# Two residual convolutions on one core: a different split of the first units' work, a different load order, and one statistics pass at another step

## The chip, the cores and the metric

The kernel runs on one core of a Trainium2 chip. The metric is the device time of one execution in microseconds (us). The kernel before takes 1325.9 us, the median of three runs from 1325.75 to 1326.11 us. Lower is better. Everything is float32.

## The reference, cut to what matters

The input `x` has 32 images, 384 channels and 56 x 56 pixels. Two layers follow each other, each with its group norm (12 channels to a group, no learned scale) and a residual add:

```python
def _gn(v, G=32, eps=1e-5):
    m = jnp.mean(g, axis=(2, 3, 4), keepdims=True)      # one group of 12 channels of one image
    s = jnp.var(g, axis=(2, 3, 4), keepdims=True)
    return ((g - m) / jnp.sqrt(s + eps)).reshape(v.shape)

x = x + conv0(_gn(x) + pe)    # depthwise, circular over the height: 56 taps, plus a bias
x = x + conv1(_gn(x))         # depthwise, 3 x 3, padding 1
```

## The kernel before

One **unit** is one group of 12 channels and 16 of the 32 images, so there are 64 units. A unit lies in SBUF as a tile `X` of 128 partitions: 56 rows of even columns in the lower half, 56 rows of odd columns in the upper half, with one row of ones in each. The free side holds 12 channels x 16 images x 28 columns. There are six such buffers, and SyncE loads each in six parts.

Both convolutions are matrix products over the height. `layer0(n)` does channel n of the first (its weights `W0` are a 56 x 56 circular matrix, and one row carries bias, position term and mean). The second takes three calls for each channel: `neighbours`, `centre` and `far_neighbours`.

Each group norm goes through these stages:

- **Statistics.** For layer 0 ScalarE takes the first 7 images of a unit (two passes each with an accumulator, L489 and L490) and VectorE takes the other 9 (`bn_stats`, L250). For layer 1 ScalarE takes all 16 (L493).
- **Sums.** `squares` on ScalarE (L499), then small matmuls over the partitions into the PSUM tile `sums` (L391 to L419).
- **Scale.** ScalarE reads the mean (`NEG`, L507) and its square (`MSQ`, L515), VectorE forms the variance (L270 to L276), ScalarE clamps it and takes the root (`STD`, L519 and L521), and VectorE takes the reciprocal (`SCALE`, L284).
- **Normalising into `XN`.** GpSimd makes `SHIFT` (L593) and takes 14 of the 16 images (L597), ScalarE the last two (L527). There are three `XN` buffers.

The order on each engine is written out by hand and nothing moves it. The program runs through **phases** v of twelve **steps** i. In phase v TensorE does layer 0 of unit v, and the second convolution runs 30 channels behind it (`LAG`). VectorE adds the results to `X` (L292 for layer 0, L301 for layer 1, two channels at once at even steps), and the same queue takes the statistics of unit v+2 in three thirds, at steps 6 and 8 and at step 0 of the next phase. `centre(q)` waits until the pair of channels four before it has been added, since it writes the same PSUM bank.

For each group of channels (two units) there is also a **constant row** of `W0`: TensorE computes it (L433), ScalarE copies it to `ROWS` (L537), four tiny DMAs put it in its place (L544 on ScalarE's queue for the first two groups, L193 on SyncE's for the rest), and VectorE sums the whole of `W0` (`sum_w0`, L264) in odd phases at step 7. `GAIN` is what layer 0 added to the row of ones. A DMA moves it (L200), VectorE sums it (L259) into a tile `GAINS`, and the mean of layer 1 comes from it.

Of the kernel before, what the change touches and what calls it, by code (L numbers as in the profile page):

```python
# [5 lines left out]
SIDE = 64  # L6
H = 56
# [23 lines left out]
STAT_IMAGES = (7, NB)  # L31
POOL_IMAGES = 14
# [18 lines left out]
def residual_convs(nc, x_h, w0_h, w1_h, marks_h, out_h):  # L51
    with ExitStack() as ctx:
# [11 lines left out]
        W0 = [sb(f"W0_{k}", [128, CG, OUT + 1]) for k in range(2)]  # L64
# [5 lines left out]
        GAINS = [sb(f"GAINS{k}", [SIDE, NB]) for k in range(3)]  # L70
# [43 lines left out]
        xn_act = [sem(f"xn{l}_act") for l in range(2)]  # L114

# [14 lines left out]
        PHASES = range(-3, UNITS + 4)  # L130

# [3 lines left out]
        def rows_group(v):  # L135
# [8 lines left out]
                     if exists(u) for b in range(STAT_IMAGES[l])]  # L144
        act_count = {(l, u): k + 1 for k, (l, u, b) in enumerate(act_order) if b == STAT_IMAGES[l] - 1}
        norm_order = [(l, u) for v in PHASES for l, u in ((0, v + 1), (1, v - 1)) if exists(u)]
        norm_place = {lu: k for k, lu in enumerate(norm_order)}

# [11 lines left out]
        def _(sp):  # L160
# [80 lines left out]
        def _(dve):  # L241
            def statistics(u, third):
                n = NB - STAT_IMAGES[0]
                for b in range(STAT_IMAGES[0] + n * third // 3, STAT_IMAGES[0] + n * (third + 1) // 3):
                    if b == STAT_IMAGES[0]:
                        dve.wait_ge(x_loaded[u % NX], 16 * PARTS * (u // NX + 1))
                        if u >= 2:
                            for s in range(2):
                                dve.wait_ge(sums_done[0][s], u - 1)
                    last = nc.vector.bn_stats(ST0[u % 2][:, b].rearrange("p a s -> p (a s)"), X[u % NX][:, :, b, :])  # L250
                if third == 2:
                    last.then_inc(dve_stats, 1)

            def sum_gain(u):
                dve.wait_ge(gain_moved, 16 * (u + 1))
                if u >= 3:
                    for s in range(2):
                        dve.wait_ge(sums_done[1][s], u - 2)
                nc.vector.tensor_reduce(out=GAINS[u % 3][0:2 * CG], in_=GAIN[:], axis=mybir.AxisListType.X, op=ALU.add  # L259
                                        ).then_inc(gain_summed, 1)  # L260

            def sum_w0(g):
                dve.wait_ge(rows_placed[g % 2], 64 * (g // 2 + 1))
                nc.vector.tensor_reduce(out=W0[g % 2][:, :, ONE], in_=W0[g % 2][:, :, 0:H], axis=mybir.AxisListType.X,  # L264
# [20 lines left out]

            def add_conv0(n):
# [15 lines left out]

            for bank in conv1:
                nc.vector.memset(bank[:], 0.0).then_inc(psum_cleared, 1)
            nc.vector.memset(conv0[:], 0.0).then_inc(psum_cleared, 1)
            nc.vector.memset(sums[:], 0.0).then_inc(psum_cleared, 1)
            dve.wait_ge(st_cleared, 2)
            dve.wait_ge(gains_filled, 3)

            for v in PHASES:  # L310
                for i in range(CG):
# [9 lines left out]
                    if i == 7 and rows_group(v - 1) is not None:  # L321
# [342 lines left out]
```

## Time and profile before

| | |
|---|---|
| median of three runs | 1325.9 us |
| the profiled execution | 1324.68 us |
| its span | 1322.9 us |
| TensorE (PE) busy | 1270.2 us, 96% |
| ScalarE (ACT) busy | 1172.4 us, 89% |
| VectorE (DVE) busy | 1128.6 us, 85% |
| GpSimd (POOL) busy | 1105.0 us, 84% |
| DMA, mean | 304 GB/s |
| TensorE busy from 0 to 80 us | 32.5 us |
| TensorE busy from 200 to 1200 us | 1000 us |

The span is the stretch from the first to the last instruction that the profiler records. What the profiled execution has over its span, 1.8 us, lies around it. Busy shares are averages over the whole span: the two last lines show that TensorE's idle time is nearly all in the first 80 us. A busy TensorE need not be at its peak, since its matmuls overlap in the array and their ends are modelled.

### The profile page before, as it was taken

How to read it: one execution, taken by the hardware profiler on the slowest of the kernel's cores; microseconds unless marked ns; L12 is line 12 of the kernel's file. 1: busy time of each engine (PE TensorE's matmuls, PEld its weight loads, DVE VectorE, ACT ScalarE, POOL GpSimd, SP SyncE). 2: the span in 40 equal slices, each digit the busy share in tenths (PEclk: the TensorE clock that was granted, in tenths of full speed). 3: DMA queues.
4: the chain of work that ended last, by engine and by line, in shares of the span. 5: the costliest groups of instructions: out<-in, count | busy, mean ns of one | idle time of the engine just before them, and what ended most of it. 6: DMA issues, size and time to landing. Idle time of an engine off the chain costs nothing.

```text
span 1322.9 us, 42045 instructions
## 1 busy us (share of the span) xinstructions
PE 1270.2 (96%) x14848; PEld 703.1 (53%) x14848; DVE 1128.6 (85%) x1892; ACT 1172.4 (89%) x4770; POOL 1105.0 (84%) x1929
## 2 busy tenths in 40 slices
PE   0689999999999999999999999999999999999998
PEld 0235555555555555555555555555555555555555
DVE  3579989988998988899898899889889989988853
ACT  5699999999999999999999999999999999999740
POOL 1499889889888988988888898898889889888842
PEclk9999999999999999999999999999999999999999
DMA  9529999999999999999999999999999999998533
GB/s 377 211 99 323 310 323 325 328 330 324 322 314 331 318 329 331 330 305 329 326 327 327 328 327 315 321 323 330 325 327 326 310 329 325 327 328 307 186 144 154
DMA packets 123362, 402.49 MB, mean 304 GB/s; under 512 B 15120, under 2 KB 16656, under 8 KB 123152
## 3 DMA queue, kind: packets, MB, share of 16 engines
q1 hardware_dynamic: 123056, 399.79, 86.4%
q8 instruction: 118, 1.93, 0.6%
q14 instruction: 92, 0.75, 0.2%
q10 hardware_dynamic: 96, 0.01, 0.0%
HBM read 220.65 MB, written 176.16 MB: 300 GB/s over the span
## 4 chain that ended last, share of the span: by engine, by line
PE 93%; POOL 3%; ACT 1%; DVE 1%; issue 1%; DMA 1%; ACTq 0%; SPq 0%; DVEq 0%; POOLq 0%
PE conv L355 24%; PE conv L376 23%; PE conv L347 22%; PE conv L363 19%; POOL XN L597 3%; PE sums L433 1%; DMA X<-x 1%; PE sums L400 0%; ACTq L544 0%; PE sums L411 0%; PE sums L393 0%; ACT SKIP L493 0%; ACT SKIP L490 0%; PE sums L391 0%; PE sums L408 0%
## 5 line engine op out<-in xcount | busy, mean ns | idle before, releaser
L597 POOL TENSOR_SCALAR XN<-X,NEG,SCALE 128x336 f32<-128x336 f32 x1792 | 1080.8, 621 | 26.3 <-PE conv L363 26.1
L376 PE MATMUL conv<-XN,W 64*57 64x448 f32 x3072 | 721.0, 542 | 21.7 <-POOL XN L597 18.1
L355 PE MATMUL conv<-XN,W 64*56 64x448 f32 x3072 | 734.1, 541 | 0.1
L347 PE MATMUL conv<-XN,W 64*56 64x448 f32 x3072 | 720.0, 540 | 1.9 <-POOL XN L597 1.7
L363 PE MATMUL conv<-XN,W 64*56 64x432 f32 x3072 | 706.9, 527 | 0.0
L301 DVE TENSOR_TENSOR X<-conv,X 128x896 f32<-128x896 f32 x384 | 415.3, 1081 | 88.0 <-PE conv L363 87.7
L493 ACT ACTIVATE SKIP<-X 128x336 bf16<-128x336 f32 x1024 | 477.8, 469 | 2.9 <-issue 2.9
L292 DVE TENSOR_TENSOR X<-conv,X 128x896 f32<-128x896 f32 (+1 forms) x512 | 424.1, 829 | 15.2 <-PE conv L376 15.0
L376 PEld LDWEIGHTS conv<-XN,W 64*57 64x57 f32 x3072 | 201.2, 128 | 176.2 <-issue 136.4
L363 PEld LDWEIGHTS conv<-XN,W 64*56 64x56 f32 x3072 | 214.3, 126 | 98.6 <-issue 58.0
L355 PEld LDWEIGHTS conv<-XN,W 64*56 64x56 f32 x3072 | 207.5, 126 | 95.6 <-PE conv L347 27.1
L250 DVE BATCH_NORM_STATS2 ST<-X 128x6 f32<-128x336 f32 x576 | 251.5, 488 | 5.2 <-DMA X<-x 5.2
L347 PEld LDWEIGHTS conv<-XN,W 64*56 64x56 f32 x3072 | 196.5, 126 | 101.0 <-issue 56.0
L489 ACT ACTIVATE SKIP<-X 128x336 bf16<-128x336 f32 x448 | 209.4, 467 | 0.0
L490 ACT ACTIVATE SKIP<-X 128x336 bf16<-128x336 f32 x448 | 209.3, 467 | 0.0
L493 ACT ACTIVATION_READ_ACCUMULATOR SKIP<-X 128x1 f32 x1024 | 192.6, 188 | 0.0
L527 ACT ACTIVATE XN<-X,SHIFT,SCALE 128x336 f32<-128x336 f32 x256 | 156.6, 660 | 20.1 <-POOL SHIFT L593 17.8
L593 POOL TENSOR_TENSOR SHIFT<-NEG,SCALE 128x2 f32<-128x2 f32 x128 | 24.9, 195 | 166.7 <-DVE SCALE L284 166.7
L490 ACT ACTIVATION_READ_ACCUMULATOR SKIP<-X 128x1 f32 x448 | 83.7, 187 | 0.0
L489 ACT ACTIVATION_READ_ACCUMULATOR SKIP<-X 128x1 f32 x448 | 83.7, 187 | 0.0
L507 ACT ACTIVATE NEG<-sums 128x16 f32<-128x16 f32 x128 | 23.4, 183 | 54.6 <-PE sums L411 29.2
L270 DVE SCALAR_TENSOR_TENSOR PSQ<-sums,MSQ 128x16 f32<-128x16 f32 x64 | 11.2, 175 | 70.8 <-ACT MSQ L515 70.8
(40 smaller groups left out, 577.8 us busy)
## 6 DMA issues: line engine op xcount, KB each, us to landing
X<-x SPq DMA_DIRECT2D x384, 448.0 KB, 5.4
out<-X SPq DMA_DIRECT2D x384, 448.0 KB, 4.2
W<-w SPq DMA_DIRECT2D x32, 1008.0 KB, 8.5
W<-w SPq DMA_DIRECT2D x32, 348.0 KB, 6.1
GAIN<-X SPq DMA_DIRECT2D x64, 42.0 KB
W<-ROWS SPq DMA_DIRECT2D x120, 1.3 KB
W<-ROWS ACTq DMA_DIRECT2D x8, 1.3 KB
MARKS<-marks SPq DMA_DIRECT2D x1, 57.5 KB, 6.6
```

Of the source, the lines that this page charges most:

```text
L250: last = nc.vector.bn_stats(ST0[u % 2][:, b].rearrange("p a s -> p (a s)"), X[u % NX][:, :, b, :])
L292: nc.vector.tensor_tensor(x, conv0[:, n % 3 + 1 - channels:n % 3 + 1, 0:N], x, ALU.add).then_inc(x1_done, 1)
L301: nc.vector.tensor_tensor(x, conv1[pair % 2][:, :, 0:N], x, ALU.add).then_inc(x2_done, 1)
L347: nc.tensor.matmul(conv1[q // 2 % 2][LIVE[s], q % 2, 0:N], W1[u // 2 % 2][PART[s], c, 1, :], normalised(1, u)[PART[s], c].rearrange("p b v ...
L355: nc.tensor.matmul(conv1[q // 2 % 2][LIVE[s], q % 2, 0:N], W1[u // 2 % 2][PART[1 - s], c, 2 - 2 * s, :], normalised(1, u)[PART[1 - s], c]. ...
L363: nc.tensor.matmul(bank[:, :, 1 - s:V - s], W1[u // 2 % 2][PART[1 - s], c, 2 * s, :], normalised(1, u)[PART[1 - s], c, :, s:V - 1 + s], st ...
L376: nc.tensor.matmul(conv0[WIDE[s], n % 3, 0:N], W0[u // 2 % 2][PART[s], c, 0:OUT], normalised(0, u)[PART[s], c].rearrange("p b v -> p (b v) ...
L489: nc.scalar.activation(skip(), x, ACT.Square, accum_out=st[:, b, 0, 0:1])
L490: nc.scalar.activation(skip(), x, ACT.Copy, scale=1.0 / HALF, accum_out=st[:, b, 0, 1:2]).then_inc(act_images, 1)
L493: nc.scalar.activation(skip(), x, ACT.Square, accum_out=ST1[u % 2][:, b:b + 1]).then_inc(act_images, 1)
L527: last = nc.scalar.activation(normalised(l, u)[:, :, b, :], X[u % NX][:, :, b, :], ACT.Identity, bias=SHIFT[l][u % 2][:, b - POOL_IMAGES:b ...
L597: last = nc.gpsimd.tensor_scalar(normalised(l, u)[:, :, b, :], X[u % NX][:, :, b, :], NEG[l][u % 2][:, b:b + 1], SCALE[l][u % 2][:, b:b + ...
```

## The change

The first two units get a split of their own, for units 0 to 4 the images whose statistics ScalarE takes are 4, 4, 4, 2 and 4 instead of 7, and VectorE takes the others. In units 0 and 1, layer 0's normalising is split into images 0 to 5 on GpSimd, 6 to 10 on VectorE and 11 to 15 on ScalarE. ScalarE's order in the first phases is another: the first constant row comes ahead of everything, and the scale of a unit ahead of other statistics. The loads begin with the marks and the first `W0`, and units 4 and 5 are loaded behind two waits for layer 0's results. VectorE clears the small `sums` bank first. In every phase VectorE's statistics come in four parts instead of three, and the first of them, one image of nine, stands at step 3 instead of step 6. The tile `GAINS` is gone: VectorE writes the column sums of `GAIN` into the mean's own tile `NEG`, of which layer 0 now has three.

```diff
-STAT_IMAGES = (7, NB)
-POOL_IMAGES = 14
+ACT_STATS = 7
+STAT_PARTS = (0, 1, 3, 6, 9)
+EARLY_STATS = (4, 4, 4, 2, 4)
+EARLY = 2
+NORM_SPLIT = (14, 14)
+EARLY_SPLIT = {(0, 0): (6, 11), (0, 1): (6, 11)}
...
+            sp.dma_start(MARKS[:], marks_h).then_inc(marks_loaded, 16)
+            load_w0(0)
             for p in range(PARTS):
                 load_x(0, p)
-            sp.dma_start(MARKS[:], marks_h).then_inc(marks_loaded, 16)
-            load_w0(0)
...
-            for u in range(3, NX):
-                for p in range(PARTS):
-                    load_x(u, p)
+            for p in range(PARTS):
+                load_x(3, p)
             move_gain(0)
+            place_rows(1)
+            for p in range(PARTS):
+                load_x(4, p)
             move_gain(1)
+            for p in range(PARTS):
+                load_x(5, p)
...
-                nc.vector.tensor_reduce(out=GAINS[u % 3][0:2 * CG], in_=GAIN[:], ...
+                nc.vector.tensor_reduce(out=negative_mean(0, u)[0:2 * CG], in_=GAIN[:], ...
...
+            def normalise_early(l, u):
+                if (l, u) in EARLY_SPLIT:
+                    wait_buffer(dve, l, u)
+                    dve.wait_ge(scale_ready[l], u + 1)
+                    for b in range(*EARLY_SPLIT[l, u]):
+                        last = nc.vector.tensor_scalar(normalised(l, u)[:, :, b, :], X[u % NX][:, :, b, :],
+                                                       negative_mean(l, u)[:, b:b + 1], SCALE[l][u % 2][:, b:b + 1],
+                                                       ALU.add, ALU.mult)
+                    last.then_inc(xn_dve, 1)
...
                     if i == 0 and exists(v + 1):
-                        statistics(v + 1, 2)
+                        statistics(v + 1, 3)
...
+                    if i == 3 and exists(v + 2):
+                        statistics(v + 2, 0)
                     if i == 3 and exists(v + 1):
                         variance(0, v + 1)
                     if i == 4 and exists(v + 1):
                         scale(0, v + 1)
+                        normalise_early(0, v + 1)
                     if i == 6 and exists(v + 2):
-                        statistics(v + 2, 0)
+                        statistics(v + 2, 1)
                     if i == 8 and exists(v + 2):
-                        statistics(v + 2, 1)
+                        statistics(v + 2, 2)
...
             act.wait_ge(marks_loaded, 16)
+            nc.scalar.activation(STD[0][:, 0:1], TINY, ACT.Sqrt, bias=TINY)
+            copy_rows(0)
+            place_rows(0)
             act.wait_ge(st_cleared, 2)
...
+                if v < EARLY and exists(v + 1):
+                    squares(v + 1)
+                    mean(0, v + 1)
+                    deviation(0, v + 1)
+                    normalise(0, v + 1)
                 if exists(v - 1):
                     statistics(1, v - 1, range(0, 4))
```

VectorE's queue at the start of the program, before, reads as follows. `ST_0` and `ST_1` are the statistics of units 0 and 1, `W_0` is the first group's `W0`.

```order
L306 MEMSET sums 128x512
L250 BN_STATS ST_0<-X 128x6 x9
L270 SCALAR_TENSOR_TENSOR PSQ<-sums,MSQ 128x16
L273 SCALAR_TENSOR_TENSOR VAR<-sums,PSQ 128x16
L284 RECIPROCAL SCALE_0<-STD 128x16
L250 BN_STATS ST_1<-X 128x6 x3
L264 TENSOR_REDUCE W_0<-W_0 128x12
L250 BN_STATS ST_1<-X 128x6 x6
```

And this is the same place now:

```order
L273 BN_STATS ST_0<-X 128x6 x12
L284 TENSOR_REDUCE W_0<-W_0 128x12
L273 BN_STATS ST_1<-X 128x6
L290 SCALAR_TENSOR_TENSOR PSQ<-sums,MSQ 128x16
L293 SCALAR_TENSOR_TENSOR VAR<-sums,PSQ 128x16
L304 RECIPROCAL SCALE_0<-STD 128x16
L311 TENSOR_SCALAR XN<-X,NEG_0,SCALE_0 128x12x28 x5
L273 BN_STATS ST_1<-X 128x6 x11
```

Three more images of unit 0, the sum of `W0` and one image of unit 1 moved ahead of unit 0's variance, and five images of its normalising are new.

ScalarE's queue from the first constant row on, before, behind seven images of statistics:

```order
L537 ACTIVATE ROWS<-sums 128x342
L544 DMA W_0<-ROWS 1x6x57 x4
L499 ACTIVATE ST_0<-ST_0 128x18
L507 ACTIVATE NEG_0<-sums 128x16
```

And now, where these are the queue's first instructions:

```order
L588 ACT_TABLE_LOAD
L588 ACTIVATE STD<-MARKS 128x1
L577 ACTIVATE ROWS<-sums 128x342
L584 DMA W_0<-ROWS 1x6x57 x4
L528 ACTIVATE SKIP,ST_0<-X 128x336
L529 ACTIVATE SKIP,ST_0<-X 128x336
```

The copy and the four DMAs went from behind the statistics of unit 0 to ahead of them, and there is one table load where there were two.

VectorE's queue in an odd phase from step 3 to step 8, before:

```order
L270 SCALAR_TENSOR_TENSOR PSQ<-sums,MSQ 128x16
L273 SCALAR_TENSOR_TENSOR VAR<-sums,PSQ 128x16
L301 TENSOR_TENSOR X<-conv_0,X 128x896
L292 TENSOR_TENSOR X<-conv,X 128x896
L284 RECIPROCAL SCALE_0<-STD 128x16
L292 TENSOR_TENSOR X<-conv,X 128x448
L259 TENSOR_REDUCE GAINS<-GAIN 24x16
L301 TENSOR_TENSOR X<-conv_1,X 128x896
L250 BN_STATS ST_1<-X 128x6 x3
L292 TENSOR_TENSOR X<-conv,X 128x896
L264 TENSOR_REDUCE W_1<-W_1 128x12
L301 TENSOR_TENSOR X<-conv_0,X 128x896
```

The same stretch of the same queue now:

```order
L273 BN_STATS ST_1<-X 128x6
L290 SCALAR_TENSOR_TENSOR PSQ<-sums,MSQ 128x16
L293 SCALAR_TENSOR_TENSOR VAR<-sums,PSQ 128x16
L331 TENSOR_TENSOR X<-conv_0,X 128x896
L322 TENSOR_TENSOR X<-conv,X 128x896
L304 RECIPROCAL SCALE_0<-STD 128x16
L322 TENSOR_TENSOR X<-conv,X 128x448
L279 TENSOR_REDUCE NEG_1<-GAIN 24x16
L331 TENSOR_TENSOR X<-conv_1,X 128x896
L273 BN_STATS ST_1<-X 128x6 x2
L322 TENSOR_TENSOR X<-conv,X 128x896
L284 TENSOR_REDUCE W_1<-W_1 128x12
```

One of three `bn_stats` went from between the two layer-1 adds to ahead of the variance.

## Rows read from the trace of the kernel before

**Rows 1.** The page: busy time, share of the span and instructions of TensorE.

```profile
PE 1270.2 (96%) x14848; PEld 703.1 (53%) x14848; DVE 1128.6 (85%) x1892; ACT 1172.4 (89%) x4770; POOL 1105.0 (84%) x1929
```

**Rows 2.** TensorE's waits before 80 us: total us, times, longest us.

```profile
PE conv L376 <- POOL XN L597: 18.1, 3, 12.0
...
PE sums L433 <- DMA W<-w: 11.5, 1, 11.5
```

**Rows 3.** The chain of waits at the start: start us, us, what.

```profile
3.30 6.99 DMA X<-x
```

**Rows 4.** Timeline to 36 us: start us, us, instruction, [idle before <-releaser].

```profile
10.42 3.79 DVE L250 BATCH_NORM_STATS2 ST<-X 128x6 f32<-128x336 f32 x9 [5.25 <-DMA X<-x]
...
18.20 0.43 ACT L537 ACTIVATE ROWS<-sums 128x342 f32<-128x342 f32 x1
...
18.66 3.38 ACTq L544 DMA_DIRECT2D W<-ROWS  x4
...
22.08 0.23 ACT L499 ACTIVATE ST<-ST 128x18 f32<-128x18 f32 x1 [3.45 <-issue]
...
23.90 0.18 ACT L507 ACTIVATE NEG<-sums 128x16 f32<-128x16 f32 x1 [1.59 <-PE sums L411]
...
25.15 1.28 ACT L521 ACT_TABLE_LOAD   x1
...
27.29 8.44 POOL L597 TENSOR_SCALAR XN<-X,NEG,SCALE 128x336 f32<-128x336 f32 x14
...
31.31 1.21 ACT L527 ACTIVATE XN<-X,SHIFT,SCALE 128x336 f32<-128x336 f32 x2
...
35.79 4.73 PE L376 MATMUL conv<-XN,W 64*57 64x448 f32 x12 [11.99 <-POOL XN L597]
```

**Rows 5.** Timeline from 42 to 79 us, same columns.

```profile
42.07 0.18 ACT L507 ACTIVATE NEG<-sums 128x16 f32<-128x16 f32 x1 [7.57 <-PE sums L411]
...
43.97 0.24 DVE L284 RECIPROCAL SCALE<-STD 128x16 f32<-128x16 f32 x1
...
45.96 1.62 DVE L292 TENSOR_TENSOR X<-conv,X 128x896 f32<-128x896 f32 x2
...
78.94 0.59 PE L347 MATMUL conv<-XN,W 64*56 64x448 f32 x2 [1.69 <-POOL XN L597]
```

**Rows 6.** Timeline of VectorE in an odd phase, from step 3.

```profile
600.34 0.17 DVE L270 SCALAR_TENSOR_TENSOR PSQ<-sums,MSQ 128x16 f32<-128x16 f32 x1 [0.56 <-ACT MSQ L515]
...
601.15 1.09 DVE L301 TENSOR_TENSOR X<-conv,X 128x896 f32<-128x896 f32 x1 [0.43 <-PE conv L363]
...
608.30 1.07 DVE L301 TENSOR_TENSOR X<-conv,X 128x896 f32<-128x896 f32 x1
```

**Rows 7.** Timeline of TensorE, the same odd phase, around step 10.

```profile
607.87 0.57 PE L363 MATMUL conv<-XN,W 64*56 64x432 f32 x2
...
609.42 0.13 PEld L347 LDWEIGHTS conv<-XN,W 64*56 64x56 f32 x2 [0.45 <-DVE X L301]
...
610.22 0.54 PE L376 MATMUL conv<-XN,W 64*57 64x448 f32 x2
...
610.44 0.62 PE L355 MATMUL conv<-XN,W 64*56 64x448 f32 x2
```

**Rows 8.** Timeline of TensorE, the even phase after it.

```profile
627.51 0.57 PE L363 MATMUL conv<-XN,W 64*56 64x432 f32 x2
...
629.17 0.57 PE L376 MATMUL conv<-XN,W 64*57 64x448 f32 x2
...
629.86 0.54 PE L355 MATMUL conv<-XN,W 64*56 64x448 f32 x1
```

**Rows 9.** SyncE's queue at 593 us (last part of a unit) and its landing.

```profile
L163 SPq DMA_DIRECT2D X<-x x1: 473/473/473, 593.0 to 593.0; - x1
...
DMA to landing us min/median/max: 6.7/7.0/7.4
```

**Rows 10.** The same landing at 127 us, the latest of all.

```profile
DMA to landing us min/median/max: 7.9/8.2/8.6
```

More of the change, by code:

```diff
@@ L241, in _, with statistics @@
         def _(dve):
[L242 to L245, printed above, removed]
+            def statistics(u, part):
+                first = stat_images(0, u)
+                n = NB - first
+                for b in range(first + n * STAT_PARTS[part] // 9, first + n * STAT_PARTS[part + 1] // 9):
+                    if b == first:
                         dve.wait_ge(x_loaded[u % NX], 16 * PARTS * (u // NX + 1))
@@ L255, in sum_gain @@
                 dve.wait_ge(gain_moved, 16 * (u + 1))
[L256 to L259, printed above, removed]
+                nc.vector.tensor_reduce(out=negative_mean(0, u)[0:2 * CG], in_=GAIN[:], axis=mybir.AxisListType.X, op=ALU.add
                                         ).then_inc(gain_summed, 1)
@@ L397, in begin_sums @@
                     pe.wait_ge(gain_summed, u + 1)
-                    nc.tensor.matmul(means[1][WIDE[0]], GAIN_AVG[PART[0]], GAINS[u % 3][:], start=True, stop=True)
+                    nc.tensor.matmul(means[1][WIDE[0]], GAIN_AVG[PART[0]], negative_mean(0, u)[PART[0]], start=True, stop=True)
                     for s in range(2):
@@ L418, in end_sums @@
                         if s == 1:
-                            last = nc.tensor.matmul(means[1][WIDE[1]], GAIN_AVG[PART[0]], GAINS[u % 3][:],
+                            last = nc.tensor.matmul(means[1][WIDE[1]], GAIN_AVG[PART[0]], negative_mean(0, u)[PART[0]],
                                                     start=True, stop=True)
@@ L432, in constant_rows @@
                         rows, c, at = PART[1 - t if second else t], t * PAIRS + m, CONST + m * OUT
-                        last = nc.tensor.matmul(sums[BOTH[t], at:at + OUT], W0[g % 2][rows, c, :], W0[g % 2][rows, c, 0:OUT],
+                        last = nc.tensor.matmul(sums[BOTH[t], at:at + OUT], W0[g % 2][rows, c, 1:OUT + 2], W0[g % 2][rows, c, 0:OUT],
                                                 start=True, stop=True)
@@ L504, in mean @@
                     act.wait_ge(sums_done[l][s], u + 1)
-                if u >= 2:
-                    act.wait_ge(xn_pool[l], u - 1)
-                nc.scalar.activation(NEG[l][u % 2][:], means[l], ACT.Copy)
-                if l == 0:
-                    if u >= 3:
-                        for s in range(2):
-                            act.wait_ge(sums_done[1][s], u - 2)
-                    nc.scalar.activation(GAINS[u % 3][SIDE // 2:SIDE // 2 + 1], means[0][SIDE // 2:SIDE // 2 + 1], ACT.Copy)
+                if l == 0 and u >= 3:
+                    for s in range(2):
+                        act.wait_ge(sums_done[1][s], u - 2)
+                if l == 1 and u >= 2:
+                    act.wait_ge(xn_pool[1], u - 1)
+                    if (1, u - 2) in early_count:
+                        act.wait_ge(xn_dve, early_count[1, u - 2])
+                nc.scalar.activation(negative_mean(l, u)[:], means[l], ACT.Copy)
                 if u >= 1:
@@ L562, in _ @@
                     statistics(1, v - 1, range(4, 8))
-                if exists(v + 1):
+                if v >= EARLY and exists(v + 1):
                     mean(0, v + 1)
@@ L585, in _ @@
                 nc.gpsimd.memset(ST0[k][:], 0.0).then_inc(st_cleared, 1)
-            for k in range(3):
-                nc.gpsimd.memset(GAINS[k][:], 1.0).then_inc(gains_filled, 1)
             def normalise(l, u):
```

109 lines of the change are left out of this document (64 added, 45 removed).

## The prediction, made before the changed kernel ran

> **What bounds the kernel now.** I read the page first: TensorE is busy for 96% of the span [rows 1]. The table of waits then says where the rest is: three waits for GpSimd's normalising (18.1 us) and one of 11.5 us for the first loads, all before 80 us; after that the view lists no wait of a matmul [rows 2]. So a change can win in two places: the first 79 us, until the first `centre` at 78.94 us [rows 5], and stretches where TensorE counts as busy but its weight loads wait. For these I looked at the weight loads, whose waits are listed apart. In every odd phase one waits 0.45 us for a VectorE add [rows 7].
>
> **The start, unit 0.** The chain is: the six loads, 6.99 us long [rows 3], seven images of statistics on ScalarE from 11.7 us (X0 landed at 10.4, then a table load of 1.28) to 18.20, which is 0.93 us each, the copy of `ROWS` (0.43) and its DMAs (3.38), and only then `squares` at 22.08 us [rows 4].
>
> - *Loads.* X0 had landed at 10.4 us [rows 4], marks and W0 at 11.5 [rows 2]. They change places, so X0 lands at 11.4.
> - *Constant row.* W0 lands at about 3.3 + 1.1 = 4.4 us. Copy and DMAs take 3.8 us and fit before 11.4, with 3 us left for TensorE's small matmuls. They leave the path.
> - *Statistics.* ScalarE takes 4 x 0.93 = 3.7 us, to 15.1. VectorE's nine took 3.79 us, 0.42 each [rows 4]. Twelve take 5.1 us, to 16.5, and are late now. `squares` starts at 16.5 instead of 22.08: 5.6 us won.
> - *Scale.* The second table load (1.28 us) goes off the path, and with it the copy into `GAINS`, which I take at the 0.2 us of its neighbour [rows 4]. Won: 1.5. VectorE has the sum of W0 and one image of unit 1 ahead of the variance. X1 lands 7 us behind X0, at 18.4 us, so the image is done at 18.8, which is when `MSQ` comes (16.5 + 1.8 to `NEG`, + 0.4). That costs nothing.
> - *Normalising.* GpSimd's 14 images take 8.44 us, 0.60 each; six take 3.6. ScalarE's two take 1.21, so its five take 3.0 [rows 4]. VectorE's five have no row: its image of `bn_stats` (0.42) reads as many elements and is nearest, the lower end is nothing, the upper GpSimd's 0.60. None ends after GpSimd. Won: 8 x 0.60 = 4.8.
>
> The first convolution starts 5.6 + 1.5 + 4.8 = 11.9 us earlier, at 23.9 instead of 35.79.
>
> **The start, units 1 and 2.** From the first convolution to unit 1's `NEG` are 6.3 us and to its `SCALE` another 1.9 [rows 4, 5], less the 0.2 of the copy. Both stay, since VectorE is done with unit 1's statistics at 20.1 + 5 x 0.42 + 11 x 0.42 = 26.8 us, before TensorE reaches the sums. `SCALE` of unit 1 is at 31.9 us.
> From there VectorE is the bound. Ahead of unit 2's sums its queue holds 5 images of normalising (2.1 us), 11 of statistics (4.6) and the adds of channels 5 to 11, two pairs of 1.6 us and one short one of 0.5 (3.7) [rows 5]. That gives 32.1 + 10.4 = 42.5 us. Another add (1.0) lets TensorE reach the sums; these, the variance, an add and the root take 2.7 more. `SCALE` of unit 2 comes at 46.3, and GpSimd's 14 images end at 55.2.
> ScalarE starts layer 1's sixteen images of unit 0 after its two normalised ones, at 47.9 us. At 0.467 us (an image of seven had two such passes) that is 7.5, to 55.4. Sums to `NEG` take 1.3, variance, add and root 1.9, so `SCALE` is at 58.6. GpSimd begins at 59.0 and ends 8.4 us later at 67.4.
> The first `centre` comes at 67.4 instead of 78.94: **11.5 us won**. X4 and X5 now wait for layer 0, but X4 is issued at about 45 and needed at 62, X5 at 60 and needed after 75. A load takes 7 us, so neither is late. Since TensorE is never waited out afterwards, all of this reaches the end.
>
> **The moved pass.** In odd phases VectorE is without a pause from 601.15 us to the add at 608.30 [rows 6], for which `centre` of step 10 waits. One of the three images of statistics between is now gone: 0.42 us earlier. How much of it does TensorE gain? `centre` and `layer0` run in two quarters of the array, the neighbours' matmuls in the other two. In the odd phase the latter go from 607.87 to 610.44, 2.57 us [rows 7]; in the even phase, without the wait, from 627.51 to 629.86, 2.35 us [rows 8]. These quarters lose only 0.22 us, and they have no slack behind it; the next `layer0`, at 610.22 and 629.17, loses 2.35 - 1.66 = 0.69. I take 0.22, with 0 and 0.42 as ends. `sum_w0` and layer-1 adds meet in the 30 odd phases from 3 to 61: 6.6 us won (0 to 12.6).
> The price stands at step 3: the image now waits for its unit's last load three steps sooner. In the odd phase that was issued at 593.0 and had landed at 600.4 [rows 9]; VectorE is free at 599.8 [rows 6]. Image 0.42, variance 0.4: the queue is at the add at 601.2 instead of 601.15. Nothing lost. The latest landing took 8.6 us [rows 10]; the same phase would then add at 602.4, 1.3 us late, of which the array hides what it hid above (0.69 - 0.22, about 0.45). Two of 29 odd phases had 8.6 us, the others 6.4 to 7.8: 2 x 0.8 = 1.6 us lost. In even phases VectorE has over a microsecond free there.
>
> **Sum.** 1324.7 - 11.5 - 6.6 + 1.6 = 1308.2 us for the profiled execution. The median lies 1.2 us above it, so I predict **1309.4 us**.
>
> **A rule against the trace.** The Trainium skill, "VectorE: DVE Perf Modes", section "The perf-mode tier table (the rule you actually need)", says that a float32 `tensor_scalar` in SBUF runs two elements a cycle. No row here shows one. By that page's estimate an image would take 0.24 us, the second five on the path would save 0.9 us, and the sum would be 1308.5.
>
> **Rivals.**
>
> - *A, the wait at step 10 costs all it shows.* The neighbours' quarters catch up and each odd phase gives the whole 0.42: 12.6 instead of 6.6 and nothing lost at step 3, 1325.9 - 11.5 - 12.6 = 1301.8 us. For it: `layer0` behind it is 0.69 us late. Against it: rows 7 and 8.
> - *B, the start alone.* Another bound of the same length stands behind the add at step 10, or late loads eat the gain: 1325.9 - 11.5 = 1314.4. For it: the landings are within 0.1 us of the point where they count.
> - *C, VectorE and GpSimd take turns while both normalise.* Then VectorE's five images (2.1 us by the nearest row) lengthen GpSimd's six, and the first convolution starts 2.1 us later: 1311.5. GpSimd's images keep their 0.60 us beside VectorE's `bn_stats` [rows 4], but that is another kind of instruction. The Trainium skill, "GPSIMD Engine Reference", section "8. Key points", states that both share SBUF interfaces and collide with VectorE's two-port modes.
> - *D, slower: the image at step 3 is late in every odd phase.* VectorE's queue stands until the load has landed, the adds behind it are late, and TensorE waits. To eat the 18.1 us of both gains it takes 0.6 us in each of 30 phases, thus an add 1.05 us late and a landing that took about 8.4 us. At the 8.6 us of rows 10 everywhere the loss is 24 us: 1325.9 - 18.1 + 24 = 1332. Against it: 27 of 29 landed within 7.8.
> - *E, it doesn't do what it says.* The chain through ScalarE's layer-1 images or the constant row's DMAs takes the place of what is removed at the start, and little is won: 1324.
>
> **Chances.** The forecast, with C inside it, has 0.52, A 0.17, B 0.24, D 0.04 and E 0.03. The range reaches from A to a little past B: 1301.5 to 1316. A measurement of this kernel tells 0.2% (2.7 us) from no change. Faster by more than that holds in all but D and E: 0.93; within it 0.03; slower 0.04.
>
> **What would show it.** Right: the first `L415` matmul at about 24 us, the first `centre` at about 67, no table load at unit 0's root, and the wait of `centre` at step 10 gone or below 0.1 us, with units 19.3 us apart instead of 19.4. Wrong: a `centre` later than 70 us (VectorE's queue in units 1 and 2 was priced too low), GpSimd images over 0.60 us in the first 37 us (C), the step-3 image waiting for a load in most odd phases (D), or odd phases as long as before (B).

## The result

The changed kernel takes 1315.0 us, the median of four runs from 1313.22 to 1315.55, beside 1326.0 us for the kernel before on the same chip: a ratio of 0.9914, 95% interval 0.9897 to 0.9931. It is 11.0 us faster where I had forecast 16.5. The time lies inside the range and the direction is right, but all three terms of the sum are off: the start gave less, the moved pass more, and the late loads took more. The last two errors, about 4 us each, nearly cancel, and that the time still lies inside the range is in part luck.

The profiled execution took 1313.22 us and its span is 1311.4 us, 11.5 shorter than before. First TensorE's busy row of the page, which answers to [rows 1]:

```profile
PE 1267.1 (97%) x14848; PEld 723.0 (55%) x14848; DVE 1141.7 (87%) x1921; ACT 1142.6 (87%) x4644; POOL 1102.3 (84%) x1910
```

The timeline of the start (start us, us, instruction, idle before and its releaser) answers to [rows 4] and [rows 5]:

```profile
11.69 5.01 DVE L273 BATCH_NORM_STATS2 ST<-X 128x6 f32<-128x336 f32 x12 [6.53 <-DMA X<-x]
...
16.74 0.24 ACT L538 ACTIVATE ST<-ST 128x24 f32<-128x24 f32 x1 [1.23 <-DVE ST L273]
...
19.93 0.25 DVE L304 RECIPROCAL SCALE<-STD 128x16 f32<-128x16 f32 x1 [0.62 <-ACT STD L560]
20.22 2.69 DVE L311 TENSOR_SCALAR XN<-X,NEG,SCALE 128x336 f32<-128x336 f32 x5
...
20.45 4.16 POOL L644 TENSOR_SCALAR XN<-X,NEG,SCALE 128x336 f32<-128x336 f32 x6
...
24.66 4.73 PE L415 MATMUL conv<-XN,W 64*57 64x448 f32 x12 [6.18 <-POOL XN L644]
...
32.44 0.24 DVE L304 RECIPROCAL SCALE<-STD 128x16 f32<-128x16 f32 x1
...
47.42 0.24 DVE L304 RECIPROCAL SCALE<-STD 128x16 f32<-128x16 f32 x1
...
56.77 0.27 PE L437 MATMUL sums<-NEG,MARKS 64*57 64x16 f32 x1 [6.75 <-ACT SKIP L532]
...
59.14 0.18 ACT L551 ACTIVATE NEG<-sums 128x16 f32<-128x16 f32 x1 [2.42 <-PE sums L458]
...
61.55 0.24 DVE L304 RECIPROCAL SCALE<-STD 128x16 f32<-128x16 f32 x1
...
70.60 1.75 PE L382 MATMUL conv<-XN,W 64*56 64x448 f32 x4 [2.44 <-POOL XN L644]
```

The chain is the forecast one, station by station, and drifts off step by step: first convolution at 24.66 (23.9 forecast), `SCALE` of unit 1 at 32.44 (31.9), of unit 2 at 47.42 (46.3), of layer 1 at 61.55 (58.6), first `centre` at 70.60 (67.4; before 78.94). The start gives 8.3 us, not 11.5.

Something new stands there. These rows are stretches of the changed kernel; the columns are the stretch, its length, busy us of TensorE, its weight loads, VectorE, ScalarE and GpSimd, then TensorE's granted clock, the DMA share and GB/s:

```profile
54.00:57.00 3.00, 0.23 (x5) 0.23 (x6) 0.23 (x1) 2.72 (x12) 2.48 (x5) 0.50 0.05 19
57.00:59.00 2.00, 2.00 (x18) 1.48 (x18) 0.00 (x0) 0.00 (x0) 0.00 (x0) 0.50 0.00 0
71.00:73.00 2.00, 2.00 (x10) 0.86 (x10) 1.14 (x3) 2.00 (x10) 2.00 (x4) 0.50 0.74 289
75.00:77.00 2.00, 2.00 (x26) 1.14 (x21) 1.35 (x2) 0.22 (x2) 2.00 (x4) 1.00 0.00 0
```

The third number from the end of a row is the clock. It stood at its 1.2 GHz level (0.50) from about 54 to 60 us and again at 71 to 73. TensorE had been idle for 6.75 us before the sums at 56.77, and for 2.44 before the `centre` at 70.60. The kernel before had 1.00 in the same stretches:

```profile
54.00:57.00 3.00, 1.63 (x17) 0.50 (x13) 1.62 (x2) 2.44 (x11) 0.00 (x0) 1.00 0.01 4
71.00:73.00 2.00, 1.83 (x10) 0.40 (x6) 1.25 (x3) 2.00 (x7) 2.00 (x5) 1.00 0.58 162
```

Behind the first `centre` the gain shrinks: the same later `centre`, 12.7 us behind the first in the kernel before (91.63 us), comes at 84.97, which is 6.7 us earlier, so 1.7 of the 8.3 are gone.

In the long middle the pass shows. Weight loads that wait for a VectorE add (total us, times, longest us), first before, then after:

```profile
PEld conv L347 <- DVE X L301: 19.7, 61, 0.6
```

```profile
PEld conv L382 <- DVE X L331: 8.3, 43, 0.2
```

The 0.45 us waits of step 10 [rows 7] are gone; what is left are short ones of 0.2. The pace is read from `sum_w0`, which comes once in two units. Before, then after:

```profile
297.36 0.83 DVE L264 TENSOR_REDUCE W<-W 128x12 f32<-128x672 f32 x1
336.13 0.83 DVE L264 TENSOR_REDUCE W<-W 128x12 f32<-128x672 f32 x1
```

```profile
289.22 0.84 DVE L284 TENSOR_REDUCE W<-W 128x12 f32<-128x684 f32 x1
327.64 0.84 DVE L284 TENSOR_REDUCE W<-W 128x12 f32<-128x684 f32 x1
```

Two units take 38.42 us instead of 38.77. But of the 29 such distances in the changed kernel nine are more than 0.1 us longer, up to 39.67, and in eight of these a load is 0.8 us late or more. At its longest, VectorE's image of step 3 waits 1.93 us:

```profile
707.81 0.51 DVE L273 BATCH_NORM_STATS2 ST<-X 128x6 f32<-128x336 f32 x1 [1.93 <-DMA X<-x]
```

The last part of that load in SyncE's queue (its issue, then issue to landing):

```profile
L178 SPq DMA_DIRECT2D X<-x x1: 605/605/605, 699.1 to 699.1; - x1
...
DMA to landing us min/median/max: 8.7/8.7/8.7
```

After 80 us this line waits 26 times for its load, 19.2 us in all, 25 times in an odd phase. Before it never did. Set against the distances of `sum_w0`, these waits have a plain price: one of up to 0.7 us costs next to nothing, and a longer one costs what it has over 0.68 us (a wait of 1.13 makes the two units 0.45 us longer, 1.32 makes 0.66, 1.93 makes 1.25).

The account of the 11.5 us, from `centre` and `sum_w0` in the two traces: first `centre` 8.3 earlier; 1.7 given back behind it; then 5.7 won up to 1204 us; and 0.9 lost at the very end, between the last add and the end of the span (3.7 us before, 4.6 after). The last one goes with the change: the stretch is 4.6 to 4.7 us in all six traces of kernels in which VectorE normalises part of unit 1, and 3.7 in all eight others. Why an edit at 32 us shows at the last store is not known.

### The profile page after: what moved, and what is told of

Same layout as the page of the kernel before. It is cut to its first block, busy times and chain, and to the rows that moved or that the text cites. A ratio compares the mean times of both kernels' runs of the same rounds, so it can differ in the third digit from the quotient of the medians.

```text
span 1311.4 us, 41868 instructions
## 1 busy us (share of the span) xinstructions
PE 1267.1 (97%) x14848; PEld 723.0 (55%) x14848; DVE 1141.7 (87%) x1921; ACT 1142.6 (87%) x4644; POOL 1102.3 (84%) x1910
## 3 DMA queue, kind: packets, MB, share of 16 engines
q8 instruction: 118, 1.93, 0.6%
## 4 chain that ended last, share of the span: by engine, by line
PE 92%; POOL 3%; DMA 2%; DVE 1%; issue 1%; SPq 0%; ACT 0%; DVEq 0%; POOLq 0%; ACTq 0%
PE conv L390 26%; PE conv L415 22%; PE conv L382 21%; PE conv L398 20%; POOL XN L644 3%; DMA X<-x 2%; PE sums L472 1%; DVE X L322 1%; PE sums L439 1%; PE sums L450 0%; SPq L178 0%; PE sums L432 0%; DVE ST L273 0%; PE sums L455 0%; PE sums L447 0%
## 5 line engine op out<-in xcount | busy, mean ns | idle before, releaser
L415 PE MATMUL conv<-XN,W 64*57 64x448 f32 x3072 | 722.8, 543 | 11.5 <-POOL XN L644 6.2
L398 PE MATMUL conv<-XN,W 64*56 64x432 f32 x3072 | 714.8, 527 | 0.0
L532 ACT ACTIVATE SKIP<-X 128x336 bf16<-128x336 f32 x1024 | 478.1, 471 | 0.0
L273 DVE BATCH_NORM_STATS2 ST<-X 128x6 f32<-128x336 f32 x593 | 264.4, 490 | 26.9 <-DMA X<-x 26.8
L398 PEld LDWEIGHTS conv<-XN,W 64*56 64x56 f32 x3072 | 234.8, 127 | 92.3 <-issue 50.9
L390 PEld LDWEIGHTS conv<-XN,W 64*56 64x56 f32 x3072 | 219.3, 126 | 95.1 <-PE conv L382 27.6
L382 PEld LDWEIGHTS conv<-XN,W 64*56 64x56 f32 x3072 | 196.1, 126 | 94.1 <-issue 57.2
L528 ACT ACTIVATE SKIP<-X 128x336 bf16<-128x336 f32 x431 | 201.6, 468 | 4.8 <-DMA X<-x 4.8
L529 ACT ACTIVATE SKIP<-X 128x336 bf16<-128x336 f32 x431 | 201.6, 468 | 0.0
L532 ACT ACTIVATION_READ_ACCUMULATOR SKIP<-X 128x1 f32 x1024 | 194.9, 190 | 0.0
L567 ACT ACTIVATE XN<-X,SHIFT,SCALE 128x336 f32<-128x336 f32 x262 | 160.0, 660 | 24.4 <-POOL SHIFT L640 21.6
L640 POOL TENSOR_TENSOR SHIFT<-NEG,SCALE 128x2 f32<-128x2 f32 (+1 forms) x128 | 25.4, 198 | 160.7 <-DVE SCALE L304 150.4
L529 ACT ACTIVATION_READ_ACCUMULATOR SKIP<-X 128x1 f32 x431 | 80.7, 187 | 0.0
L528 ACT ACTIVATION_READ_ACCUMULATOR SKIP<-X 128x1 f32 x431 | 80.7, 187 | 0.0
L472 PEld LDWEIGHTS sums<-W 64*58 64x58 f32 x768 | 33.0, 132 | 27.0 <-issue 24.7
```

The source lines that it names most:

```text
L382: nc.tensor.matmul(conv1[q // 2 % 2][LIVE[s], q % 2, 0:N], W1[u // 2 % 2][PART[s], c, 1, :], normalised(1, u)[PART[s], c].rearrange("p b v ...
L390: nc.tensor.matmul(conv1[q // 2 % 2][LIVE[s], q % 2, 0:N], W1[u // 2 % 2][PART[1 - s], c, 2 - 2 * s, :], normalised(1, u)[PART[1 - s], c]. ...
L398: nc.tensor.matmul(bank[:, :, 1 - s:V - s], W1[u // 2 % 2][PART[1 - s], c, 2 * s, :], normalised(1, u)[PART[1 - s], c, :, s:V - 1 + s], st ...
L415: nc.tensor.matmul(conv0[WIDE[s], n % 3, 0:N], W0[u // 2 % 2][PART[s], c, 1:OUT + 1], normalised(0, u)[PART[s], c].rearrange("p b v -> p ( ...
L528: nc.scalar.activation(skip(), x, ACT.Square, accum_out=st[:, b, 0, 0:1])
L529: nc.scalar.activation(skip(), x, ACT.Copy, scale=1.0 / HALF, accum_out=st[:, b, 0, 1:2]).then_inc(act_images, 1)
```

## The experiments

Theory after the result: the moved pass gives nearly the whole 0.42 us of an image in each odd phase (rival A's rate), late loads take back some 5 us of it, and the start loses 3 us to mis-sized images and TensorE's clock. The rival theory is the one of the forecast: the array hides half of the wait, and the missing gain is elsewhere. Differences below are against the kernel before on the same chip (1326.0 us in the first two sets, 1324.6 in the last).

### One part alone

**pass_back** is the changed kernel with the pass where it was:

```diff
-STAT_PARTS = (0, 1, 3, 6, 9)
+STAT_PARTS = (0, 0, 3, 6, 9)
```

> The changed kernel with its one image of statistics back at step 6 (three images there, none at step 3); all else of the change stays. My theory: the moved pass won 0.35 us in each of 30 odd phases (the trace has two phases at 38.42 us where none is disturbed, against 38.77 before) and lost about 5 us again to images that waited for a load at step 3. So this kernel should be 5 us slower than the changed one, about 1320, with two phases at 38.77 us and no wait of an image for a load after 80 us. Rival 1, the pass is worth nothing and what came beyond the start is spread: 1315. Rival 2, the loads cost nothing and the pass gives its full 10.6: 1325.6.

Measured: 1322.2 us, ratio 0.9968 (0.9956 to 0.9980), 3.8 us faster than before. TensorE's wait at step 10 is back:

```profile
604.32 0.13 PEld L382 LDWEIGHTS conv<-XN,W 64*56 64x56 f32 x2 [0.42 <-DVE X L331]
```

and two units take 38.83 us, with no wait for a load. So the pass is worth 0.41 us for each two units (a group) gross, and 7.2 net (1322.2 - 1315.0).

**pass_only** is the kernel before with the moved pass and nothing else (statistics in four parts, image 7 at step 3, the edit of the change's `statistics`).

> The kernel before with only the pass moved: one image of nine at step 3, two at step 6. My theory: the same gain and loss as in the changed kernel, so 1326.0 - 5 = 1321, with two undisturbed phases at 38.42 us and waits of images for loads in odd phases of about 19 us in all. Rival 1 (the pass works only with the copy into GAINS gone, since ScalarE's MSQ otherwise bounds step 3): 1324 to 1326. Rival 2 (full gain, the losses belong to the new load order): 1315.5.

Measured: 1321.1 us, ratio 0.9966 (0.9953 to 0.9979), 4.8 us faster. Undisturbed groups take 38.41 instead of 38.77, but 28 times VectorE waits for a load, 24.8 us in all, and the long waits (1.35 to 2.17 us) again cost what they have over 0.67 us. Both kernels say the same: nearly all of the image's time comes through, and the loads eat about half. The net worth of the pass is 7.2 us by one and 4.8 by the other; the two parts alone, 3.8 and 4.8, leave 2.4 of the 11.0 us without a place, of which noise can be a part (each of the two is known to about 1.6 us).

**mean_buffer_only** is the kernel before with the third part alone:

```diff
-        W0 = [sb(f"W0_{k}", [128, CG, OUT + 1]) for k in range(2)]
+        W0 = [sb(f"W0_{k}", [128, CG, OUT + 2]) for k in range(2)]
...
-                nc.vector.tensor_reduce(out=GAINS[u % 3][0:2 * CG], in_=GAIN[:], ...
+                nc.vector.tensor_reduce(out=negative_mean(0, u)[0:2 * CG], in_=GAIN[:], ...
```

> The kernel before with one part of the change alone: the column sums go into the buffer of the mean, W0 has a column more, and the buffers GAINS are gone; start, load order and passes are those of before. Theory: this part explains the 0.06 us by which a group of two units is longer in pass_back than before (38.83 against 38.77 us, 30 groups, 1.7 us) and the 0.9 us between the last add and the end (4.7 against 3.7): about 1328.5. Rival (these two come with the early units: the load order and the other lead of the loads): no change, 1326.

Measured: 1325.1 us (11 runs), ratio 0.9994 (0.9985 to 1.0003): no change. I had expected it slower. The pace did come with this part:

```profile
295.88 0.84 DVE L262 TENSOR_REDUCE W<-W 128x12 f32<-128x684 f32 x1
334.71 0.84 DVE L262 TENSOR_REDUCE W<-W 128x12 f32<-128x684 f32 x1
```

38.83 us a group, 0.06 more than before, 1.7 over the run, while the irregular groups that are missing (0.8) and the third `sum_w0`, with which the regular groups begin, 1.4 us earlier, make up for more. `sum_w0` itself grew by 0.01 us only; where the other 0.05 sit is not settled. The 0.9 us at the end did not come (3.7 here).

### The late loads

In SyncE's queue the 1 MB load of `W1` stood ahead of the last parts of the unit that an odd phase needs. Two ways out were tried.

**pass_behind_variance** puts the variance ahead of the image at step 3:

```diff
-                    if i == 3 and exists(v + 2):
-                        statistics(v + 2, 0)
                     if i == 3 and exists(v + 1):
                         variance(0, v + 1)
+                    if i == 3 and exists(v + 2):
+                        statistics(v + 2, 0)
```

> The changed kernel with the order of step 3 turned round: first the variance, then the one image. The image then starts at the place where VectorE stood idle for 0.4 us in front of the layer-1 add, some 0.4 to 0.9 us later than now, and the variance no longer stands behind it. My theory: the loss comes from images that wait for a load and hold up the add behind them, so waits for loads shrink from 19 us to under 6 and the time by 2 to 4 us, to 1311 to 1313. Rival (what is lost is the variance's own delay, not the add's): also faster, but the waits for loads stay. Rival (loads cost nothing): 1315.

Measured: 1314.8 us (six runs, 1309.4 to 1317.9), ratio 0.9910 (0.9895 to 0.9925). The waits fell from 26 (19.2 us) to 15 (8.3 us), but single ones of 1.2 to 1.6 us stayed, and the time is that of the changed kernel: the expected 2 to 4 us didn't come. The trace shows why. With the variance ahead, the image stands closer to the add, and its wait is paid from about 0.32 us on instead of 0.68 (waits of 0.71, 1.19 and 1.64 us make their groups 0.38, 0.86 and 1.32 longer). Shorter waits with less slack cost nearly the same: 4.6 us over the 29 groups instead of 5.2.

**w1_load_later** moves the load itself:

```diff
-                if u % 2 == 1 and u // 2 + 2 < NGROUP:
-                    for s in range(2):
-                        sp.wait_ge(conv1_done[s], CG * (u + 1))
-                    load_w1(u // 2 + 2)
+                    if u % 2 == 0 and p == 4 and u >= 2 and u // 2 + 1 < NGROUP:
+                        for s in range(2):
+                            sp.wait_ge(conv1_done[s], CG * u)
+                        load_w1(u // 2 + 1)
```

> The changed kernel with the 1 MB load of W1 issued later: behind the fifth part of the next even unit instead of right behind the odd unit's last store. In odd phases the last part of a unit was issued behind that load and took 6.4 to 8.6 us to land, in even phases, without it, 4.3 to 5.6. My theory: the wait at step 3 is the queue behind W1, so with the load moved the landing falls to about 5 us, no image waits at step 3 and two phases take 38.42 us throughout: 5 us faster, about 1310. Rival 1 (the DMA engines are 94% busy anyway, the landing stays near 7 us): 1315. Rival 2, slower: W1 now delays ROWS or the next unit's last part, images wait in even phases instead: 1315 to 1318.

Measured: 1310.6 us (1308.6 to 1311.4), ratio 0.9882 (0.9869 to 0.9895), 4.4 us faster than the changed kernel. In odd phases the last part of a unit now lands in 4.5 us (median) instead of 7.3, in even ones in 6.2 instead of 5.0. The number of waits hardly fell (24, 17.8 us), but they now stand in even phases, where VectorE has time over:

```profile
148.58 0.51 DVE L273 BATCH_NORM_STATS2 ST<-X 128x6 f32<-128x336 f32 x1 [0.42 <-DMA X<-x]
149.01 0.16 DVE L290 SCALAR_TENSOR_TENSOR PSQ<-sums,MSQ 128x16 f32<-128x16 f32 x1
149.20 0.17 DVE L293 SCALAR_TENSOR_TENSOR VAR<-sums,PSQ 128x16 f32<-128x16 f32 x1
150.02 1.09 DVE L331 TENSOR_TENSOR X<-conv,X 128x896 f32<-128x896 f32 x1 [0.64 <-PE conv L398]
```

Look at the last row: after a load that came 0.42 us late VectorE still waits 0.64 us for TensorE before the add, so nobody paid. All 24 waits are in even phases; those up to 1.3 us cost next to nothing there, and the 29 groups have 0.7 us in all over 38.42 each, where the changed kernel had 5.2. What a late load costs is set by the slack of its phase: 0.68 us in the odd one, about 1.3 in the even one.

**pass_w1_later** puts moved pass and later load on the kernel before.

> The kernel before with the moved pass and the later load of W1 and nothing else, its start untouched. Theory (each odd phase gives the whole image of VectorE's time, 0.36 us from group to group between 38.77 and 38.41, and only the late loads hid part of it): 29 to 30 groups of 0.36 and a few that were longer before give 11 to 12 us, thus 1314 to 1315. By my first step (the array hides half of the wait) it would be 1319.

Measured: 1314.7 us beside 1324.6, ratio 0.9924 (0.9912 to 0.9937), 9.9 us faster, under the 11 to 12 expected. Its undisturbed groups take 38.36 us, 0.41 less than before, as much as between pass_back and the changed kernel. But eight groups are 0.2 to 0.7 us longer; in five of them an image of an even phase waits 1.56 us or more, in the other three the cause is open. It is well over the 6.6 of my step in the forecast. Beside w1_load_later (15.4 faster on its chip) it leaves 5.5 us to all of the start.

### The start

**warm_array** puts matmuls whose results are overwritten into TensorE's two long pauses:

```diff
+            def warm(u, times):
+                pe.wait_ge(w1_loaded[0], 16)
+                for _ in range(times):
+                    for s in range(2):
+                        nc.tensor.matmul(conv1[0][LIVE[s], 0, 0:N], W1[0][PART[s], 0, 1, :], ...
...
+                    if (v, i) == (2, 6):
+                        warm(2, 2)
                     if 0 <= q < CHANNELS:
                         centre(q)
+                    if (v, i) == (1, 9):
+                        warm(1, 7)
```

> Nine extra pairs of matmuls, whose results are overwritten, are put into TensorE's two long pauses of the changed kernel: seven pairs before the sums at 56.77 us (6.75 us of pause) and two before the first centre at 70.60 us (2.44 us). Theory (the pause takes the clock down to its 1.2 GHz level, and the matmuls behind it pay): the granted clock stays near 1.0 between 54 and 75 us, NEG of layer 1 comes about 1.2 us earlier, the stretch from the first centre to the one of step 2 shrinks from 14.3 to the 12.7 us of the kernel before, together 2.8 us: about 1312. Rival (the clock falls for another reason, or the wait is VectorE's and GpSimd's anyway): the time stays at 1315, or rises by up to 1 us if the extra pairs stand in the way.

Measured: 1312.7 us (1308.9 to 1317.9), ratio 0.9892 (0.9878 to 0.9906). The mechanism is plain in the trace: the clock is 1.00 from 32 us on, from `SCALE` of unit 2 to the first `centre` are 21.49 us instead of 23.18, and from there to the later `centre` 12.68 instead of 14.37. That is 1.69 + 1.69. The other traces agree. From the end of ScalarE's layer-1 images to `NEG` are 2.42 us in all six with the new start and without the extra matmuls, and 1.46 in the four with them. From the first `centre` to the later one are 14.2 to 14.4 us in the four traces in which the clock fell there, and 12.6 to 12.7 in the ten others. The time says so only weakly, since this execution had 28 us of waits for loads; the price is read better below.

**unit1_without_vector** takes VectorE out of unit 1's normalising (its signals are counted accordingly):

```diff
-EARLY_SPLIT = {(0, 0): (6, 11), (0, 1): (6, 11)}
+EARLY_SPLIT = {(0, 0): (6, 11), (0, 1): (11, 11)}
```

> Unit 1 is normalised by GpSimd (11 images) and ScalarE (5), VectorE takes none. Theory (VectorE's queue bounds units 1 and 2): its five images of 0.54 us between the SCALE of unit 1 and that of unit 2 are gone, SCALE of unit 2 comes at 44.8 instead of 47.4 us, the first centre at 68.0 instead of 70.6, and the time is about 1312.4. GpSimd's eleven images end at 32.95 + 11 x 0.60 = 39.6 us, before TensorE is done with unit 0, if they take 0.60 us each without VectorE's normalising beside them; at 0.69 each they end at 40.5 and still hide. Rival (ScalarE's layer-1 images or GpSimd are the bound): the first centre stays at 70.6 and the time at 1315.

Measured: 1313.0 us (1310.0 to 1314.5), ratio 0.9899 (0.9885 to 0.9912). That is 2.0 us faster than the changed kernel. From `SCALE` of unit 1 to `SCALE` of unit 2 are 13.10 us instead of 14.98: 1.9 of the 2.7 us that VectorE saved. The rest is lost because GpSimd's eleven images do not hide, as I had expected: TensorE waits 1.30 us for the last of them, and then VectorE 0.66 us for TensorE.

```profile
40.28 2.47 PE L415 MATMUL conv<-XN,W 64*57 64x448 f32 x12 [1.30 <-POOL XN L644]
...
42.14 1.62 DVE L322 TENSOR_TENSOR X<-conv,X 128x896 f32<-128x896 f32 x2 [0.66 <-PE conv L415]
```

And GpSimd's images have another length without VectorE's normalising beside them. This is GpSimd's timeline in the kernel w1_warm_unit1 below, unit 0 with VectorE and unit 1 without:

```profile
20.98 4.15 POOL L655 TENSOR_SCALAR XN<-X,NEG,SCALE 128x336 f32<-128x336 f32 x6
...
33.14 6.67 POOL L655 TENSOR_SCALAR XN<-X,NEG,SCALE 128x336 f32<-128x336 f32 x11
```

On the mean 0.69 us an image beside VectorE's `tensor_scalar`, 0.61 beside VectorE's adds and `bn_stats`. Rival C's mechanism exists, at 0.09 us an image, 0.5 us in unit 0. The means hide who pays. These are the single images of unit 0 in the changed kernel (shortest, median and longest in ns, then first and last start):

```profile
L311 DVE TENSOR_SCALAR XN<-X,NEG,SCALE x5: 449/600/756, 20.2 to 22.2; 128x336 f32<-128x336 f32 x5
L644 POOL TENSOR_SCALAR XN<-X,NEG,SCALE x6: 620/692/917, 20.5 to 24.0; 128x336 f32<-128x336 f32 x6
```

VectorE's first two images take 0.45 us and start 0.37 apart. Once GpSimd works too, both engines start an image every 0.68 us, where GpSimd without VectorE's starts one every 0.60. So VectorE is slowed far more than GpSimd, and the mean of 0.54 us mixes undisturbed and slowed images.

**w1_warm_unit1** joins the three edits.

> The changed kernel with three edits together: the load of W1 behind the fifth part of the next unit, the extra matmuls in the two pauses, and unit 1 without VectorE. If each is worth what it is alone (4.4 measured, 2.8 and 2.6 expected) the time is 1315 - 9.8 = 1305; if the pause before the sums goes with VectorE's images, one of the last two is worth nothing: about 1308.

Measured: 1303.8 us (1302.4 to 1304.0), ratio 0.9830 (0.9817 to 0.9844): 22.2 us faster than before and 11 faster than the changed kernel, 1.2 better than the sum that I had expected and 2.5 better than what the three edits had measured alone (4.4, 2.3 and 2.0). Its stretches in the same order as above:

```profile
54.00:57.00 3.00, 1.90 (x22) 1.32 (x24) 0.17 (x1) 1.31 (x8) 0.81 (x2) 1.00 0.00 0
57.00:59.00 2.00, 1.36 (x9) 0.38 (x6) 1.83 (x4) 1.96 (x9) 0.50 (x2) 1.00 0.00 0
71.00:73.00 2.00, 2.00 (x30) 1.03 (x24) 2.00 (x3) 1.43 (x7) 2.00 (x5) 1.00 0.00 0
```

Two kernels take one edit away again.

**w1_unit1** is without the extra matmuls.

> w1_warm_unit1 without the extra matmuls. It is the quieter place to read their price, since with the load of W1 moved the runs of one kernel spread by 1.5 us only. Theory (TensorE's clock falls in the pauses and costs 1.7 us before the first centre and up to 1.7 behind it): 1303.8 + 1.7 to 3.4 = 1305.5 to 1307.2. Rival (the extra matmuls are worth nothing): 1303.8.

Measured: 1306.1 us beside 1324.6, ratio 0.9858 (0.9845 to 0.9872), 18.6 faster than before where w1_warm_unit1 is 22.2. The extra matmuls are worth 3.6 us, at the upper end of the theory; 1.7 of it are in the trace (its clock fell from 53 to 60 us and not behind the first `centre`); one group was also 2.5 us longer in that execution, so the rest is not told apart.

**w1_warm** has VectorE back in unit 1.

> w1_warm_unit1 with unit 1 split as in the changed kernel, VectorE taking its five images. Between SCALE of unit 1 and SCALE of unit 2 lay 14.98 us with them and 13.10 without: 1303.8 + 1.9 = 1305.7. Rival (VectorE's share of unit 1 is worth nothing): 1303.8.

Measured: 1307.8 us, ratio 0.9876 (0.9861 to 0.9891), 16.8 faster: VectorE's five images cost 5.4 us and not 1.9. The trace has the reason, a third pause in which the clock falls:

```profile
38.00:42.00 4.00, 3.91 (x28) 1.90 (x32) 3.01 (x7) 1.51 (x8) 0.00 (x0) 0.57 0.01 4
```

While VectorE normalises unit 1, its adds stand back and TensorE waits 1.7 and 1.26 us for them. In w1_warm, w1_load_later and pass_behind_variance the clock fell there, and the two `SCALE` are 16.56, 16.56 and 16.78 us apart; in the traces of the changed kernel, of warm_array and of pass_back it did not, and they are 14.98, 14.97 and 15.38 apart. So this costs about 1.6 us in some executions. That makes 3.5 of the 5.4 in the traced execution; another 0.9 is the end of the span, which goes with VectorE's share of unit 1 as said above; and 1 us stays open. Whether the clock fell there in the three other executions is not known: their mean clock is a little higher (0.999 instead of 0.998), and two of them are slower still.

**w1_warm_unit1_five** shifts one image of unit 0 from GpSimd to VectorE (`(0, 0): (5, 11)`).

> w1_warm_unit1 with five instead of six images of unit 0 on GpSimd and six instead of five on VectorE. Theory (GpSimd's images of 0.69 us are the last of the three engines at 4.16 us, VectorE's of 0.54 end at 2.69): GpSimd ends at 3.47, VectorE at 3.23, the first convolution starts 0.69 us earlier, at most 1303.1. Rival (with longer overlap both slow down further, or VectorE's later statistics of unit 1 take its place): 1303.8.

Measured: 1302.8 us (1301.4 to 1304.8) beside 1324.6, ratio 0.9838 (0.9824 to 0.9851). GpSimd's five took 3.61 us (0.72 each, since the long first one weighs more) and the convolution started 0.53 us earlier after its `SCALE`, but against before it is no better than w1_warm_unit1. An edit of half a microsecond can't be told here.

## Why the prediction was right and wrong, by its steps

- **The bound.** Right: what could be won lay in the first 79 us and in the weight loads' waits of odd phases, and both came out of the traces as such.
- **Unit 0.** Loads, constant row, statistics and table load as forecast (`squares` at 16.74, 16.5 forecast; `SCALE` without a table load). The term of VectorE's five images was taken at 0.42 us from `bn_stats`; they took 0.54 (2.69 / 5). They slowed GpSimd's six from 0.60 to 0.69, which is rival C, and put the first convolution 0.5 us back. C was priced at 2.1, which is taking turns in full; a quarter of it reached the convolution. The Trainium skill, "VectorE: DVE Perf Modes", section "The perf-mode tier table (the rule you actually need)", would give an estimate of 0.24 us an image. The shortest image in the trace took 0.45 us, and the measurement decides. The Trainium skill, "GPSIMD Engine Reference", section "8. Key points", states that both engines share SBUF interfaces; that both slow down side by side agrees with it.
- **Units 1 and 2.** VectorE was the bound, as forecast, with 0.6 us more for its five images. After `SCALE` of unit 2 the step failed for another reason: from the end of ScalarE's images (56.7) to `NEG` I had 1.3 us, for which no row was shown, and it took 2.4, since TensorE did those sums at 1.2 GHz after 6.75 us without work; at full clock they take 1.46. Shown by warm_array, and by w1_unit1 beside w1_warm_unit1: 1.7 us up to the first `centre`. The forecast left the clock out, and a shorter start leaves TensorE longer without work. The Trainium skill, "TensorE: Matmul & The Clock Gate", Part 1 ("The HAM clock gate"), says that an idle array is clocked at 1.2 GHz and a busy one at 2.4; the stretches above agree.
- **"All of this reaches the end".** Failed. TensorE is not waited out afterwards, but it was slow itself: 1.7 us behind the first `centre` in this execution. Of 11.5 forecast 8.3 arrived at the first `centre`, 6.7 behind it, and 5.7 at the end of the span.
- **Cost of the mean's buffer.** I had 0.2 us won at the start and no cost. Alone it makes no difference that can be told (0.9994): a slower pace (0.06 us a group) stands against an earlier first group.
- **The moved pass.** The step "the array hides half" was mis-sized: 0.22 us a phase by comparing two stretches of matmuls within one phase [rows 7, 8], 0.36 to 0.41 measured, 10 to 12 us gross instead of 6.6. The comparison looked at one half of the array for one stretch; from group to group the wait costs nearly all that it shows. Rival A was right in its rate, and the sign for it stood in the prediction: `layer0` 0.69 late.
- **The late loads.** Mis-sized the other way: 1.6 forecast, 5.2 measured (what the 29 groups have over 38.42 us each), 4.4 won back by w1_load_later. I had put VectorE's slack at step 3 as just enough, from one landing of 7.4 us, let the array hide 0.45 us of a late add, and counted two late ones. In fact 26 images waited; the first 0.68 us of each wait was free, and eight images cost more than 0.1 us. That the faster pace itself uses up slack, since all is needed earlier and the loads are not faster, is argued and was not tested alone; that the 1 MB load ahead in the queue was the lever is shown by w1_load_later.
- **Rivals.** B's time (1314.4) is nearest to what was measured, but not its reason: the start is worth 4 to 6 us net, by the kernel from which it is read, not 11.5, and the pass 5 to 7 net, not nothing. D's mechanism, a late image at step 3, is there in nearly every odd phase, but at 0.7 us on the mean instead of the 1.05 it needed, and the first 0.68 us of each wait cost nothing.

## What to carry to other kernels

An operation moved up in a queue needs its data as much earlier, so read the landing of its load against the new place in the queue, with the faster pace counted in, and put the big transfer where its delay falls into the phase with slack. To price late loads, set each wait against the length of its own period: the sum of the waits (19.2 us here) can be far above what they cost (5.2). A wait that shows in every period of a steady loop costs what it shows: measure it from period to period, not within one. When a start gets shorter by leaving the matrix engine longer without work, look at its granted clock behind each pause before counting the gain as won.

## What the runs showed of the hardware

- TensorE's granted clock fell to its 1.2 GHz level around a pause of 6.75 us ahead of layer 1's first sums, in the trace of every kernel with the new start and without the extra matmuls, and in some executions around two waits of 1.7 and 1.26 us close together (0.57 and 0.63 from 38 to 42 us, 1.00 in others of the same code up to there). Seven pairs of otherwise useless matmuls kept it at 1.00. Around 2.4 us of pause before the first `centre` it fell in the changed kernel and not in unit1_without_vector (2.37 us): the pause alone doesn't decide it. The changed kernel had another pause, of 1.23 us, five microseconds earlier.
- A fallen clock need not cost anything. With the old start, in pass_w1_later, it stood at its 1.2 GHz level from 71 to 78 us, behind a pause of 3.5 us. From `SCALE` of unit 2 to the first `centre` were 17.72 us, where the kernel before took 17.65 at full clock. GpSimd, for whose images the `centre` waits, was busy for the whole stretch:

```profile
74.00:78.00 4.00, 3.69 (x26) 2.13 (x28) 1.07 (x4) 3.35 (x17) 4.00 (x8) 0.50 0.00 0
```

- A float32 `tensor_scalar` with two per-partition operands on 128 x 336 elements took GpSimd 0.60 to 0.61 us without VectorE's beside them. VectorE's first two took 0.45 and started 0.37 apart; side by side both engines then started one every 0.68 us.
- Kernels whose images wait for loads in odd phases spread by 2.3 to 8.9 us from execution to execution (1308.9 to 1317.9 for warm_array), those with the later load of `W1` by 1.5 to 3.4, in four to six executions each.
